# Graph network with attention: the value matmuls of the last two batches take other places in the end of the kernel

### What is the reference?

```python
h = jnp.maximum(_layernorm(x, axis=-1), 0.0)
x = x + _L0_gnn_ref(h, adj, ...)          # 8 Euler steps of a graph ODE
h = jnp.maximum(_layernorm(x, axis=-1), 0.0)
x = x + _L1_gnn_ref(h, L1_gnn_W, adj)

def _L1_gnn_ref(h, W, adj):               # heads H = 4, HEAD_DIM = 32
    q, k, v = ...                         # from h @ W
    mask = jnp.where(adj == 0, -jnp.inf, 0.0)
    scores = jnp.einsum('bhid,bhjd->bhij', q, k) / np.sqrt(HEAD_DIM) + mask
    attn = jax.nn.softmax(scores, axis=-1)
    out = jnp.einsum('bhij,bhjd->bhid', attn, v)
```

### Which lines change?

For the last batch alone the second run of 16 value matmuls (of batch 14) stands behind score tile 11 instead of tile 14. In the tail the first 16 value matmuls of batch 15's first half go in front of turns 11 and 12 and the output turn of batch 14, and its second 16 go in front of turns 13 to 15.

```diff
-    PV_RANGE = [(sum(PV_AT.get(i, 0) for i in range(n)), sum(PV_AT.get(i, 0) for i in range(n + 1))) for n in range(TILES)]
+    PV_AT_END = {8: 8, 11: 8}
+    assert sum(PV_AT_END.values()) == HEADS * T and all(n % HEADS == 0 for n in PV_AT_END.values())
+
+    def pv_range(n, b):
+
+        at = PV_AT_END if isinstance(b, int) and b == B - 1 else PV_AT
+        return [sum(at.get(i, 0) for i in range(end)) for end in (n, n + 1)]
...
-                for k in range(*PV_RANGE[n]) if started(b, 1) else ():
+                for k in range(*pv_range(n, b)) if started(b, 1) else ():
...
         def tail():
             early = TILES // 2 - 1
-            transposes(TILES - LAG, LAST_B)
-            turn_out(B - 2)
-            transposes(TILES - LAG + 1, LAST_B)
             for mine in (ACT_TILES, DVE_TILES):
                 wait(pe, *copied(max(m for m in mine if m <= early), LAST_B))
             wait(pe, v_in[LAST_PAR], 16 * (LAST_B // 2 + 1))
             wait(pe, s_max, TILES * LAST_B + 13)
             last_values(0, 0, T // 2)
+            transposes(TILES - LAG, LAST_B)
+            turn_out(B - 2)
+            transposes(TILES - LAG + 1, LAST_B)
+            last_values(0, T // 2, T)
             for n in range(TILES - LAG + 2, TILES):
                 transposes(n, LAST_B)
-            last_values(0, T // 2, T)
             for m in (ACT_TILES[-1], DVE_TILES[-1]):
                 wait(pe, *copied(m, LAST_B))
```

### What does the profiler show before the change?

One profiled execution on the slowest core, in us unless ns is written; L12 is line 12 of the kernel. 1 busy time (PEld: TensorE's weight loads), 2 busy tenths in 40 slices (PEclk: granted clock), 3 DMA queues, 4 the chain that ended last, 5 costly groups with the idle time before them and its releaser, 6 DMA issues.

```text
span 645.6 us, 12992 instructions
## 1 busy us (share of the span) xinstructions
PE 614.6 (95%) x3743; PEld 476.7 (74%) x3743; DVE 476.7 (74%) x1339; ACT 400.3 (62%) x951; POOL 128.5 (20%) x122
## 2 busy tenths in 40 slices
PE   8999999999899998999999978999999999999997
PEld 6688987899778997788897756666666666666664
DVE  6766552578534777325753679999999999999996
ACT  6354321233542334412224579999999999999995
POOL 6332253024320134400223600000000011000000
PEclk9999999999999998999999998999999999999999
DMA  3010200310444001351107899888888888888831
GB/s 118 18 50 16 67 17 1 115 33 34 164 159 135 32 32 51 140 185 48 33 17 246 172 332 355 174 189 186 187 185 186 185 189 184 184 187 181 189 101 38
DMA packets 48803, 82.57 MB, mean 128 GB/s; under 512 B 5120, under 2 KB 13952, under 8 KB 48640
## 3 DMA queue, kind: packets, MB, share of 16 engines
q1 hardware_dynamic: 48336, 82.07, 47.6%
q10 hardware_dynamic: 432, 0.07, 0.1%
HBM read 52.76 MB, written 29.36 MB: 127 GB/s over the span
## 4 chain that ended last, share of the span: by engine, by line
ACT 29%; PE 22%; issue 8%; DVE 2%; ACTq 0%; DVEq 0%
ACT v L1644 19%; ACT p_t L1630 8%; PE ps_z L1323 2%; PE ps_z L1328 2%; PE ps_z L1324 2%; PE ps_u L108 2%; PE ps_v L108 2%; PE ps_u L109 2%; PE ps_u L110 2%; PE ps_v L110 2%; PE ps_v L109 1%; PE ps_t L89 1%; PE ps_s L1749 1%; PE ps_k L89 1%; ACT o_t L1640 1%
## 5 line engine op out<-in xcount | busy, mean ns | idle before, releaser
L1644 ACT ACTIVATE v<-v,low 128x512 f32<-128x512 f32 x256 | 184.5, 736 | 2.4 <-DVE low L1691 2.4
L1691 DVE CUSTOM_DVE_ANT_0 v<-ps_s,pL 128x512 f32<-128x512 f32 x256 | 167.4, 682 | 3.7 <-issue 1.5
L89 PEld LDWEIGHTS ps_t<-ident,v_raw 128*128 128x128 f32 x1024 | 112.6, 141 | 44.0 <-ACT p_t L1630 10.6
L89 PE MATMUL ps_t<-ident,v_raw 128*128 128x128 f32 x1024 | 122.1, 243 | 13.1 <-ACT p_t L1630 10.6
L1749 PE MATMUL ps_s<-pL,pH 128*128 128x512 f32 x256 | 122.6, 480 | 2.2 <-DVE low L1691 1.1
L1664 DVE COPY p_t<-ps_t 128x512 f32<-128x512 f32 x128 | 88.0, 688 | 1.5 <-PE ps_t L89 1.5
L1630 ACT ACTIVATE p_t<-ps_t 128x512 f32<-128x512 f32 x128 | 76.8, 600 | 1.4 <-PE ps_t L89 1.2
L1749 PEld LDWEIGHTS ps_s<-pL,pH 128*128 128x128 f32 x256 | 48.2, 188 | 30.8 <-DVE low L1691 17.8
L108 PE MATMUL ps_v<-rH,ut 128*128 128x384 f32 x192 | 65.9, 343 | 5.1 <-DVE v L1231 5.1
L1615 POOL TENSOR_TENSOR o_n<-o_n,x 128x512 f32<-128x512 f32 x15 | 19.3, 1289 | 253.6 <-DVE o_n L1675 253.6
L110 PE MATMUL ps_v<-rH,ut 128*128 128x384 f32 x192 | 65.1, 339 | 0.0
(11 more groups left out here) (261 smaller groups left out, 1082.9 us busy)
## 6 DMA issues: line engine op xcount, KB each, us to landing
pH<-qk_dram SPq DMA_DIRECT2D x64, 256.0 KB, 6.8
pL<-qk_dram SPq DMA_DIRECT2D x64, 256.0 KB, 7.6
qk_dram<-qk SPq DMA_DIRECT2D x12, 512.0 KB, 3.3
x_ln<-in_x SPq DMA_DIRECT2D x16, 256.0 KB, 2.9
x_res<-in_x SPq DMA_DIRECT2D x16, 256.0 KB, 2.6
x_dram<-v SPq DMA_DIRECT2D x16, 256.0 KB, 3.1
v_sb<-v_dram SPq DMA_DIRECT2D x16, 256.0 KB, 9.3
x<-x_dram SPq DMA_DIRECT2D x16, 256.0 KB, 5.3
```

The lines of the kernel that those rows point to most:

```text
L89: return pe.transpose(out.bitcast(F32R), raw, ident[:, :])
L1644: act.activation(s_ring[:, n % RING, :], s_ring[:, n % RING, :], ACT.Exp, bias=low[:, n:n + 1], scale=-1.0, accum_out=lsum[par][:, n:n + 1 ...
L1691: dve.tensor_tensor_reduce(s_ring[:, n % RING, :], ps_s[S_BANK[n]][:, :], mask[:, n // HEADS, :], -SCALE, 3.0e38, ALU.add, ALU.min, low[:, ...
```

### How long did it take before?

| | |
|---|---|
| time, median of 3 | 648.84 us (646.23 to 650.37) |
| the profiled execution | 647.61 us, span 645.6 us |
| PE busy | 614.6 us (95%) |
| DVE busy | 476.7 us (74%) |
| ACT busy | 400.3 us (62%) |
| granted TensorE clock, mean | 0.991 |

### What was predicted before the run?

The prediction took ACT to set the pace in the last 16 us, with TensorE waiting for it. +0.9 us (copy of tile 7) and +0.7 us (exposed copy) made about +1.6 on 648.84: 650.4 us, range 647.8 to 652.8.

### What happened to the run time?

The kernel needs nearly the same time, 0.43% more.

The changed kernel takes 650.95 us (median of 9 runs, 650.01 to 653.35) beside 648.76 us for the kernel before on the same chip. The ratio is 1.0043, 95% interval 1.0023 to 1.0063: 1.5 to 4.1 us slower. Measured twice more, each time on another chip, the ratio was 1.0061 (1.0045 to 1.0077) and 1.0051 (1.0031 to 1.0070).

What follows compares the result with a forecast made beforehand.

Steps and rivals of the forecast that it cites:

- the sum: In the tail of batch 15: +0.9 us from the copy of tile 7, +0.7 us of exposed copy, about +1.6 us.
- The late score 12 reaches the copy of tile 7: Batch 15: values ahead of score 12 delay VectorE's reduction of tile 12 about 1.1 us, ACT's copy of tile 7 0.9.
- The first values can't fill the wait: In front of turns of tile 11: moved values need the same copy of tile 7, so can't fill the 0.94 us.
- The exposed copy of tile 15: Before the last half of values: TensorE waits for the copy of tile 15, about 0.6 us plus handoffs; +0.7 us.
- The way the time might not have gone up: Tail: VectorE and ACT absorb late score 12, turns 11 to 15 run closer together; 648.3 us, no separate chance given.

### Why was the prediction right, and what it left out?

The forecast, 650.4 us with 647.8 to 652.8 and a loss of 1.6 us, held: the measured median is 650.95 us, the ratio 1.0043 (1.0023 to 1.0063). That the point came so close is partly luck. The profile of the changed kernel lost 3.33 us, twice the sum, and on two other chips the ratios 1.0061 and 1.0051 are losses of 4.0 and 3.3 us; a term was missing, told below under the clock. The main cause of the slowdown is the run of value matmuls of batch 14 that now stands behind score tile 11, ahead of score 12. With that run moved alone, and the tail left as it was, the kernel lost 2.58 us in its profile and had a ratio of 1.0047 (1.0032 to 1.0061), which is already the whole measured loss within its uncertainty. With the new order of the tail alone it lost 0.73 us; the two make 3.31.

- **The late score 12 reaches the copy of tile 7.** The prediction said that the run of 16 matmuls (1.92 us) ahead of score 12 delays VectorE's reduction of tile 12 by 1.1 us and the copy of tile 7 on ACT by 0.9 us. Right in its mechanism and a little small: the reduction began 1.40 us later (630.96 to 632.36), the copy 1.28 us later (634.47 to 635.75), TensorE's next work 1.17 us later. The cause is shown from two sides. With the same run behind tile 13, ahead of score 14, the loss in the profile was 0.48 us. With the run at tile 11 but the copy of tile 7 placed two exponentials earlier on ACT, TensorE's wait of 1.86 us vanished and the stretch from the value run at tile 8 to the last add fell from 20.63 to 17.91 us. The copy's data had long been there: in the changed kernel turn 7, whose result it copies, ran on TensorE at 631.98 us. The Trainium skill, page "TensorE: Matmul & The Clock Gate", section "Architectural detail: the array is 16× 32×32, not 1× 128×128", says that the queues of ScalarE and VectorE run strictly first in, first out; the trace agrees, with a copy of 0.58 us that sits behind an exponential which starts at 635.02 us.

- **The first values can't fill the wait.** The prediction said that the first 16 values of batch 15, moved in front of turn 11, need the same copy of tile 7. Right: moved alone, with the run of batch 14 at tile 14 as before, they waited 0.83 us for it and changed nothing: the stretch was 17.26 us against 17.30, the ratio 0.9991 (0.9980 to 1.0003).

- **The exposed copy of tile 15.** The prediction gave 0.7 us for moving the second 16 values away from behind turn 15, where they covered the last two copies. With the tail's order changed alone the stretch grew by 0.73 us (timed, 0.5 to 2.3 us), and a wait of 0.69 us for ACT's copy stood in front of the last 32 values, in the changed kernel as in this one.

- **The clock, which the sum lacked.** The later start of 1.17 us and the exposed copy, 0.8 us in the changed kernel's profile, make 2.0 us; that profile lost 3.33. The rest, 1.37 us, is TensorE at half clock: after the wait of 1.86 us the granted clock was 0.50 from 637.07 to 640.50 us (1.2 instead of 2.4 GHz), and two runs of 16 values took 1.30 and 1.64 us instead of 1.07. In the kernel before, whose wait is 0.94 us, it stayed at 1.00. With TensorE kept busy by 24 dummy turns (of the identity, read by nobody) in that wait the clock stayed at 1.00 and the stretch fell by 1.2 us; timed side by side the ratio was 1.0033 (1.0020 to 1.0046) with the dummy turns and 1.0051 (1.0031 to 1.0070) without, the mean granted clock 0.9925 and 0.9890. The Trainium skill, page "TensorE: Matmul & The Clock Gate", section "What's actually happening", says that a gate sets this clock by how busy TensorE has been recently; the trace agrees, with 0.50 behind the wait and 1.00 where the wait was filled. The prediction priced a longer wait only as time lost in the wait, not in the work behind it. The forecast held nevertheless: the first measurement lost 2.2 us, and the range reached 652.8 us.

- **The way the time might not have gone up**, VectorE and ACT absorbing the late score, did not happen: ACT had 0.2 us in hand at tile 14 and lost 0.59 and 0.40 us in two waits for VectorE.

What stays open: with the run at tile 13 the timed loss was 0.8 to 2.3 us where the profile shows 0.48, and in the version with the run at tile 11 and the early copy it was 0.7 to 2.1 where the profile shows 0.61. Dummy turns in the wait of the former lowered its point to 0.6 us (1.0009, 0.9995 to 1.0023), but the intervals overlap and its mean clock did not move. With the tail's order changed alone the middle of the timed loss, 1.4 us, is also above the profile's 0.73, and the mean granted clock of its timed runs is 0.9906 against 0.9928, though its profile has no fall in the tail. Each profile is one execution, and the mean doesn't say where in an execution the clock fell, so whether it falls in the tail of a part of these runs isn't settled.

### What carries over to other kernels?

Before a block of work is moved forward on one engine, read how long the consumer of what then stands behind it had been leaving that result unused: the same 1.9 us cost 2.6 us in front of score 12, which had 0.8 us in hand (1.2 us of later start, the rest half clock), and 0.5 us in front of score 14, which had 1.6. Work that looks free to move may be the cover of a wait; where the last copies were hidden behind 16 value matmuls, moving these laid 0.7 us open. When TensorE waits longer than before, look at the granted clock of the work that follows, and price the wait with it.

### What did the runs show of the hardware?

The fall of the clock was as dear as the delay that led to it: 1.17 us of later start, then 1.37 us of slower work. All four profiles in which TensorE waited 1.84 to 1.95 us for the copy of tile 7 (three of the changed kernel, one with the run at tile 11 alone) have about 3.4 us at a granted clock of 0.50 in the tail, and it begins only after the wait, 0.7 to 1.5 us after the first matmul behind it, when the engine is already busy again. The two profiles with 24 dummy turns in the same place have none there, and neither have the four with a wait of 0.82 to 1.50 us. Dummy turns in the 0.94 us wait of the kernel before changed nothing (ratio 0.9996, 0.9981 to 1.0010).
